# Routed attention: the token weights of all batches in one computation, and comparisons that take their scalars from the kept score table

### Which function is being tuned?

```python
def route(x, routing_token, num_tokens, k_eff):
    s = jnp.einsum('bnd,rd->brn', x, routing_token)[:, 0]
    scores = coor_descent(s, k_eff)
    sel_scores, sel_idx = jax.lax.top_k(scores, num_tokens)
    sel_scores = sel_scores + jax.lax.stop_gradient(1.0 - sel_scores)
    return (sel_scores, sel_idx)

light = light_attn(x, ln_g, ln_b, w_qkv_l, w_out_l)
sq, iq = route(x, rt_q, NQ, min(NQ * FETCH_K, SEQ))
skv, ikv = route(x, rt_kv, NKV, min(NKV * FETCH_K, SEQ))
xq = x[batch_idx, iq]
xkv = x[batch_idx, ikv]
routed_out = heavy_attn(xq, xkv, skv, rms_g, w_q_h, w_kv_h, null_kv, w_out_h)   # v = v * skv
routed_out = routed_out * sq[..., None]
out = jnp.broadcast_to(null_q, x.shape)
out = out.at[batch_idx, iq].set(routed_out)
return light + out
```

### What was edited?

The weights `s + (1 - s)` no longer are computed batch by batch from a copy of the batch's scores. A new function `weigh` computes them for all batches with two operations on the whole table, once, in the windowed stage just before batch 0 is prepared. The comparisons of `prep` read each token's own score straight from `scT`. So in each batch one copy (`sc`), one `tensor_scalar` (`keep`), one addition (`weight`) and one copy (`qweight`) are dropped, with the wait on the copy and the semaphore of `qweight`; the readers of the weights take them from the table.

```diff
     def scale(self, act, b, par):
...
-        act.wait_ge(self.S["weight_ready"], b + 1)
-        self.nc.scalar.copy(self.rn[:, :, D], self.weight[:, par, :, 1])
+        act.wait_ge(self.S["weight_ready"], 2)
+        self.nc.scalar.copy(self.rn[:, :, D], self.weight[:, :, b * ROUTES + 1])
...
         if part == 0:
-            link = Chain(dve, S["prep_step"], b * self.PREP)
             dve.wait_ge(S["score_in0"] if par == 0 else S["score_in1"], pair * 16 + 16)
             if not (isinstance(b, int) and b == 0):
                 dve.wait_ge(S["sel_ready"], b)
-            link(dve.tensor_copy(self.sc[:, :, :], self.m["scT"][:, :, ds(b * ROUTES, ROUTES)]))
-            dve.tensor_scalar(self.keep[:, :, :], self.sc[:, :, :], -1.0, 1.0, ALU.mult, ALU.add)
 
         r, half = divmod(part, 2)
         for c in (2 * half, 2 * half + 1):
-            own = self.sc[:, c, r:r + 1]
+            own = self.m["scT"][:, c, b * ROUTES + r:b * ROUTES + r + 1]
...
+    def weigh(self, dve):
+
+
+        dve.tensor_scalar(self.rest[:, :, :], self.m["scT"][:, :, :], -1.0, 1.0, ALU.mult, ALU.add).then_inc(self.S["weight_ready"], 1)
+        dve.wait_ge(self.S["weight_ready"], 1)
+        dve.tensor_tensor(self.weight[:, :, :], self.m["scT"][:, :, :], self.rest[:, :, :], ALU.add).then_inc(self.S["weight_ready"], 1)
+
     def choose(self, dve, b, par):
 
         if b >= 2:
             dve.wait_ge(self.S["x_ps"], b - 1)
             dve.wait_ge(self.S["selT_ps"], b - 1)
             dve.wait_ge(self.S["rn_ready"], b - 1)
-            dve.wait_ge(self.S["qweight_ready"], b - 1)
-        dve.tensor_tensor(self.weight[:, par, :, :], self.sc[:, :, :], self.keep[:, :, :], ALU.add).then_inc(self.S["weight_ready"], 1)
...
                         if g == 4:
                             dve.wait_ge(S["scT_ready"], 1)
+                            route.weigh(dve)
...
-                def query_weight(b):
-                    since(dve, S["scat_read"], b - 1)
-                    dve.tensor_copy(qweight[:, b % 2, :], weight[:, b % 2, :, 0]).then_inc(S["qweight_ready"], 1)
-
...
                     dve.wait_ge(S["t_ready"], b + 1)
-                    dve.wait_ge(S["qweight_ready"], b + 1)
 
                     for c in range(TPB):
-                        ins = dve.scalar_tensor_tensor(out=t[:, par, c, :], in0=scat_ps[:, c, :], scalar=qweight[:, par, c:c + 1], in1=t[:, par, c, :], op0=ALU.mult, op1=ALU.add)
+                        ins = dve.scalar_tensor_tensor(out=t[:, par, c, :], in0=scat_ps[:, c, :], scalar=weight[:, c, b * ROUTES:b * ROUTES + 1], in1=t[:, par, c, :], op0=ALU.mult, op1=ALU.add)
...
                     due(b + 1, spare)
                     due(b + 2, prep, 2)
-                    done(b, query_weight)
                     due(b + 2, prep, 3)
```

More of the change, by code:

```diff
@@ L550 @@
 class Route:
-    NAMES = ("score_in0 score_in1 prep_step counted weight_ready qweight_ready selT_ps unsel_ready sel_ready ssq_ready ssq_min_ready rnorm_ready rn_ready x_ps t_ready count_ps one_ready").split()
+    NAMES = ("score_in0 score_in1 prep_step counted weight_ready selT_ps unsel_ready sel_ready ssq_ready ssq_min_ready rnorm_ready rn_ready x_ps t_ready count_ps one_ready").split()
     GT, GE, TIED = range(3)
-    PREP = 3
+    PREP = 2
     def __init__(self, nc, m):
@@ L571, in __init__ @@
         self.rn = sb("rn", [P, TPB, D + 1])
-        self.sc, self.keep = (sb(n, [P, TPB, ROUTES]) for n in ("sc", "keep"))
-        self.weight = sb("weight", [P, 2, TPB, ROUTES])
+        self.rest, self.weight = (sb(n, [P, TPB, B * ROUTES]) for n in ("rest", "weight"))
         self.count, self.rank = sb("count", [P, 3, ROUTES, TPB]), sb("rank", [P, ROUTES, TPB])
@@ L649, in ranks @@
         S, count, rank = self.S, self.count, self.rank
-        link = Chain(dve, S["prep_step"], b * self.PREP + 1)
+        link = Chain(dve, S["prep_step"], b * self.PREP)
         dve.tensor_tensor(count[:, self.GE, :, 1:TPB], self.base[:, :, :], out[:, 0:ROUTES * (TPB - 1)].rearrange("p (r c) -> p r c", c=TPB - 1), ALU.subtract).then_inc(signal, 1)
@@ L1241, in heavy_phase @@
         null_k, null_vT, null_v = sb("null_k", [P, HEADS]), sb("null_vT", [P, PAIRS, HEADS]), sb("null_v", [HEADS, D])
-        qweight = sb("qweight", [P, 2, TPB])
         selT = sb("selT", [NQ, 2, TPB, P])
```

### What did one profiled run look like?

The page is one execution under the profiler, slowest core; times in us unless marked ns, Lnnn a source line. Parts: engine busy times, 40 slices in busy tenths (PEclk is TensorE's granted clock), DMA queues, the critical chain, the costliest instruction groups (busy, mean ns, idle before and its releaser), DMA issues. The chain is left out here.

```text
span 1442.3 us, 30103 instructions
## 1 busy us (share of the span) xinstructions
PE 1255.5 (87%) x9769; PEld 918.6 (64%) x9769; DVE 1149.4 (80%) x3478; ACT 1083.4 (75%) x2412; POOL 883.3 (61%) x561
## 2 busy tenths in 40 slices
PE   4784899989999899987999999669989999898997
PEld 1551466656666677764455554548878778787787
DVE  5983677776768499943788787669999999999997
ACT  4783688877866577654787777259999999999996
POOL 2773244333333235452454454269999999999996
PEclk7996899999999999998999999769999999999999
DMA  9001000000010000005322432000000000000000
GB/s 286 2 2 50 25 2 2 2 2 2 1 31 2 31 31 30 2 1 169 89 75 75 118 104 74 1 1 5 5 7 4 5 4 4 5 4 5 4 6 7
DMA packets 32748, 45.88 MB, mean 32 GB/s; under 512 B 4916, under 2 KB 23988, under 8 KB 32248
## 3 DMA queue, kind: packets, MB, share of 16 engines
q1 hardware_dynamic: 31480, 43.98, 10.0%
q10 hardware_dynamic: 1152, 0.41, 0.1%
HBM read 42.04 MB, written 2.34 MB: 31 GB/s over the span
## 5 line engine op out<-in xcount | busy, mean ns | idle before, releaser
L2531 POOL TENSOR_TENSOR e_pair<-e_ex 128x1024 f32<-128x1024 f32 x256 | 479.1, 1909 | 13.1 <-ACT e_ex L2557 13.1
L2777 DVE SCALAR_TENSOR_TENSOR e_share<-e_pair,e_best,e_ps 128x1024 f32<-128x1024 f32 x256 | 321.9, 1269 | 4.1 <-ACT e_ps L2565 3.1
L2565 ACT ACTIVATE e_ps<-e_pair,e_norm 128x1024 f32<-128x1024 f32 x256 | 284.2, 1116 | 29.8 <-DVE e_share L2777 22.8
L842 POOL TENSOR_TENSOR b_prob<-b_prob,b_rec 128x1024 f32<-128x1024 f32 x64 | 121.1, 1893 | 205.5 <-DVE b_rec L1089 205.5
L2674 PE MATMUL e_ps<-ident,e_share 128*128 128x128 f32 x2048 | 244.7, 273 | 0.1
L2674 PEld LDWEIGHTS e_ps<-ident,e_share 128*128 128x128 f32 x2048 | 227.9, 141 | 1.4 <-issue 1.1
L1870 POOL TENSOR_TENSOR d_decay<-d_grow,d_hide 128x512 f32<-128x512 f32 x64 | 86.8, 1376 | 84.9 <-DMA d_grow<-router_scores 84.9
L860 ACT ACTIVATE b_prob<-b_ps,b_nmax 128x256 f32<-128x256 f32 x256 | 117.0, 466 | 7.4 <-DVE b_nmax L1078 7.3
L1078 DVE TENSOR_REDUCE b_nmax<-b_ps 128x4 f32<-128x1024 f32 x64 | 77.3, 1208 | 16.4 <-PE b_ps L1005 16.1
L1910 ACT ACTIVATE d_decay<-d_decay,d_nsum 128x128 f32<-128x128 f32 x256 | 80.2, 389 | 11.4 <-POOL d_decay L1870 10.8
L964 PE MATMUL b_ps<-b_xnT,w_qkv_l_rows 128*128 128x512 f32 x128 | 70.9, 646 | 10.4 <-DVE LT L1118 3.8
(11 more groups left out here) (386 smaller groups left out, 2996.0 us busy)
## 6 DMA issues: line engine op xcount, KB each, us to landing
d_grow<-router_scores SPq DMA_DIRECT2D x32, 512.0 KB, 4.0
r_score<-token_scores SPq DMA_DIRECT2D x8, 512.0 KB, 4.0
d_eT<-router_scores SPq DMA_DIRECT2D x64, 64.0 KB, 4.4
BC<-mod_rows SPq DMA_DIRECT2D x1, 2560.0 KB, 9.3
BC<-mod_rows SPq DMA_DIRECT2D x1, 2304.0 KB, 10.0
X<-in_x SPq DMA_DIRECT2D x8, 256.0 KB, 6.8
out<-e_y SPq DMA_DIRECT2D x32, 64.0 KB, 1.5
e_wq_rows<-in_e_wq SPq DMA_DIRECT2D x1, 1024.0 KB, 6.4
```

The source lines that it names most:

```text
L842: nc.gpsimd.tensor_tensor(prob[:, g % 2, :, :], prob[:, g % 2, :, :], rec[:, g % 2, :].unsqueeze(2).to_broadcast([P, HPG, KSPAN]), ALU.mul ...
L2531: nc.gpsimd.tensor_tensor(pair[:, h % PAIR_SLOTS, :].rearrange("p (i j) -> p i j", j=NKEYS), ex[:, c % 2, 0, h, :].unsqueeze(2).to_broadca ...
L2565: nc.scalar.activation(scaled_ps(h), pair[:, h % PAIR_SLOTS, :], ACT.Copy, scale=norm[:, c % 2, h:h + 1]).then_inc(S["share_ready"], 1)
L2777: dve.scalar_tensor_tensor(out=share[:, h % SHARE_SLOTS, :], in0=pair[:, h % PAIR_SLOTS, :], scalar=best[:, c % 2, h, TOPK - 1:TOPK], in1= ...
```

### What were the times without the change?

| | before |
|---|---|
| time, median of 3 (lowest to highest) | 1440.58 us (1439.68 to 1442.77) |
| the profiled execution's own time | 1444.1 us |
| its span | 1442.3 us |
| busy: TensorE, VectorE, ScalarE, GpSimd | 1255.5, 1149.4, 1083.4, 883.3 us |

### What happened to the run time?

Change in run time: -0.51%.

| | before | after |
|---|---|---|
| time, median of 15 runs (lowest to highest) | 1441.16 us (1437.28 to 1449.53) | 1434.12 us (1430.83 to 1438.07) |
| ratio to before, 95% interval | | 0.9949 (0.9938 to 0.9960) |
| the profiled execution: own time, span | 1444.1 us, 1442.3 us | 1430.8 us, 1428.7 us |

The account below looks back on a forecast made before the run. The prediction took VectorE to bound most of the routed stage: 1.20 + 0.96 + about 0.3 us, 2.5 us a batch, counted as 1.6 us, 8 us in all. Other stages were to save nothing; predicted 1432.5 us, range 1429.0 to 1438.0.

Parts of the forecast that it names:

- The two operations are mostly waiting for GpSimd: Routed stage, VectorE: the dropped copy (1.20 us) and `keep` (0.96 us) each end just as a GpSimd operation does.
- The comparison for equal scores (L630) moves under the same GpSimd operation and inherits part of the wait: Routed stage, VectorE: L630, mean 552 ns, already held up by GpSimd at times, takes back an unsized part of the saving.
- TensorE's idle of 1.68 us, in front of the matmul that waits for the scatter's addition, is about what it can move forward: Routed stage: TensorE, idle 1.68 us until L1674 has read L1499's bank, gains about that before its gather becomes the limit.
- 0.3 us for the small addition and the second copy: Routed stage, VectorE: dropping these two short operations saves about 0.3 us a batch, estimated from their size.
- 1.6 us a batch, 8 us in all: Routed stage: net saving counted from 2.5 us freed a batch, over the five batches in which the copy is slow.
- The rival named: Routed stage: comparisons inherit the whole GpSimd wait, only half a microsecond a batch returns, 1438.5 us; chance of within 0.2%: 0.09.

### Why was the prediction right, and which of its steps missed?

The prediction said 1432.5 us, 8 us less, by the two dropped operations leaving VectorE's path in the routed stage; measured were 1434.12 us against 1441.16 us, 7.0 us less, ratio 0.9949 (0.9938 to 0.9960).

**Main cause.** Two operations of VectorE on 8 numbers per partition, a copy of 1.20 us and a `tensor_scalar` of 0.96 us in each of five batches, stood waiting for GpSimd, in front of the addition on VectorE for which TensorE's next matmuls waited. Put back with the wait between them, and nothing else undone, they took the kernel to 1440.9 us, ratio 0.9992 (0.9977 to 1.0007), and the routed stage to 163.4 us, against 157.6 us after the change and 163.3 us before. The rest of the change (the short addition and the second copy gone, the scalars read from the table) is worth 0.12 us a batch and nothing that shows in the stage.

**"The two operations are mostly waiting for GpSimd": right.** In the trace of before the copy ends at 573.84 us and the GpSimd operation beside it at 573.82. The same copy where GpSimd is idle took 160 ns, and at its old place in the accumulating form 150 ns, and in both cases the stage stayed at 157.5 to 157.6 us. The Trainium skill, page "SBUF — State Buffer", section "Who interferes with whom", has the rule behind it: VectorE and GpSimd share one pair of ports, which the one that issues first holds for its whole instruction; `copy` and `tensor_scalar` can take it, but not the form that also writes out its accumulator. The traces here agree, with 1204 ns (median) for the copy beside GpSimd, 160 ns (mean) without a neighbour and 150 ns in the accumulating form.

**"The comparison for equal scores (L630) moves under the same GpSimd operation and inherits part of the wait": wrong.** It kept its mean, 552 ns before and 542 ns after. The first two of a batch took 0.90 + 0.34 us before and 0.67 + 0.58 us after, the same sum. In front of each of them stands an accumulating comparison (0.74 and 0.60 us) that runs at full speed beside GpSimd, so by the time that the sensitive one comes, most of GpSimd's operation is over. VectorE's path to the scatter's addition (L1674) got shorter by 2.11 us, almost the whole 2.16 us of the two operations. That it went so is a matter of timing: with the two operations back in the accumulating form, one batch in five had its first two comparisons take 1.15 + 0.90 us, because the first came 0.04 us behind the start of a GpSimd operation.

**"TensorE's idle of 1.68 us, in front of the matmul that waits for the scatter's addition, is about what it can move forward": right, and this was the real limit.** 2.11 us came free on VectorE's path and a batch got shorter by 19.19 - 17.68 = 1.51 us. In these batches TensorE waits for VectorE no more, while VectorE now waits 3.4 us in five batches for TensorE's counts (L647). With the comparisons for equal scores left out, another 30 us of VectorE, the stage stayed at 157.6 us. With 0.71 us of matmuls left out of each batch it lost 0.67 us. So the pace after the change is TensorE's. VectorE's own pace can be estimated from the kernels in which it was the limit: a batch took 19.07 us with the copy at 1.20 and `keep` at 0.96 us, and 18.25 us with 1.20 and 0.16 us, and both leave 16.9 us without the two operations. That is less than the 17.67 us of TensorE, so the last 0.8 us that came free on VectorE had nothing to shorten.

**"0.3 us for the small addition and the second copy": too much.** The records of the two add up to 0.17 + 0.16 us, but with the copy and `keep` back and these two left out, a batch was only 0.12 us shorter than before (19.07 against 19.19 us), and behind TensorE's limit they bring nothing.

**"1.6 us a batch, 8 us in all": the batch right, the sum too high for the stage.** The 1.6 us were multiplied by five, the number of slow copies. What counted was how often TensorE stood waiting for the scatter's addition in a prepared batch, and that was four times, 1.26, 1.68, 1.68 and 1.67 us: behind the first slow copy there is no earlier batch whose result has to be added. From one of TensorE's matmuls there (L1499) to the next, four distances got shorter, by 1.42, 1.50, 1.51 and 1.51 us, and the one behind them got 0.3 us longer. Read on GpSimd's first normalisations, it is 0.9 us for the first batch, 1.4 to 1.5 us for each of the next four, and then 1.3 us given back (16.88 us instead of 15.55), in a batch through which TensorE is busy almost without a break in both kernels (15.41 us before, 16.75 after). The 1.6 us also had no working: of 2.5 us freed it took off an unsized share for the comparisons, which was nothing, and came out beside the 1.68 us of TensorE, which was the limit. So the closeness of the total, 8 us against 7.0 us, is in part luck.

The stage got 5.8 us shorter (163.33 - 157.58 = 5.75), the low edge of what the 15 runs allow (1441.16 x 0.0040 = 5.8 to 1441.16 x 0.0062 = 8.9 us). Whether the missing 1.3 us to the medians' 7.0 is chance or lies in another stage stays open. The windowed stage, from the score table to the routed stage, took 64.5 us before and 63.1 us after in the profiled executions, but 64.6 us in two of the changed kernels (two operations put where GpSimd is idle; no comparison for equal scores), so this difference can't be put down to the change.

The rival named, that the comparisons inherit the whole wait and the time stays at 1438.5 us, is excluded by their unchanged mean and by the interval, whose upper end is 0.9960 of the kernel before. (Half a microsecond in five batches would have been 2.5 us, so 1438.1 us from the 1440.58 us of before.)

### What carries over to other kernels?

What it brings is bounded not by the time freed alone but also by the idle time of the next engine: the 1.68 us of TensorE in the trace of before forecast the 1.51 us a batch, while the 2.16 us of the operations did not. And it comes back only as often as that idle time stands in the trace: four waits of TensorE, 6.3 us, against 5.8 us measured in the stage, where five slow copies had led to a forecast of 8 us.

### What did the runs show of the hardware that I had not expected?

A wait between two short operations of VectorE made the second one six times as long. Directly behind the copy, `tensor_scalar` started 0.01 us ahead of GpSimd's next operation and took 0.16 us. With a semaphore wait between them it started 0.10 us after GpSimd and took 0.96 us, until GpSimd had ended. The two kernels differ in this wait and in the source of `tensor_scalar` (the table or the copied tile), which no run separates, though with GpSimd idle it took 0.16 to 0.17 us from either; their stages took 159.3 and 163.4 us.

Of the comparisons with two inputs in SBUF, some took 1.15 to 1.19 us beside GpSimd instead of 0.34 us, both before and after the change, here after it:

```profile
571.40 1.27 POOL L1325 TENSOR_TENSOR c_t<-c_t,BC 128x512 f32<-128x512 f32 x1 [1.52 <-DVE c_t L1670]
...
571.63 1.19 DVE L626 SCALAR_TENSOR_TENSOR r_cmp_tied<-r_score,scT,after_rows 128x128 bf16<-128x128 f32 x1
```

The accumulating ones with one such input beside them kept their time. The same page of the Trainium skill, in the same section, states that an instruction of VectorE with two SBUF inputs contends with one of GpSimd that reads SBUF, and these rows agree. Even a subtraction of 4 numbers per partition with two such inputs (`c_arg`) shows it: 0.15 us as a rule, 1.24 us beside GpSimd, twice in the stage before and twice after. Such waits are still in the changed kernel; where TensorE sets the pace they cost nothing.
